# The linear attention's first 32 slots issued inside the last loop of the third layer's experts

## The chip, the cores and the metric

One NeuronCore of one Trainium2 chip runs the whole program in one launch. The metric is the device time in microseconds (us) from the first to the last instruction of an execution, as the median of three runs.

## What is computed

The reference is a decoder of four layers, each of three sublayers (attention, cross attention, a feed-forward part), on x of 16 x 256 tokens with 128 features, in float32. Each sublayer adds its result to x and layer-normalises. Two neighbouring sublayers matter here. The third layer's feed-forward part ends in a mixture of experts: `y = zeros.at[tok].add(ye * gate)` and then `x = layernorm(x + y)`. The fourth layer's attention is linear attention:

```python
q, k = relu(q), relu(k)
z = 1 / (einsum('bhd,bhdn->bhn', k.sum(-1), q) + eps)
context = einsum('bhdn,bhen->bhde', v, k)
out = einsum('bhde,bhen->bhdn', context, q) * z
x = layernorm(x + out @ w_proj.T + b_proj)
```

## The kernel before, in words

The 4096 token rows are cut in 8 chunks of 512 rows (4 tiles of 128). X holds the rows, XT their transpose (features on partitions). Each stage is a class with one method per engine; the program calls them stage by stage, so the order of an engine's work is the order of the calls, and engines meet through semaphores alone. Stage 9 is `CappedExperts`, stage 10 `LinearAttention`, stage 11 `WideCross` (the fourth layer's cross attention).

**The end of CappedExperts** is a loop over the 8 chunks, one turn each. Per turn: ScalarE (ACT) scales the second expert's rows, "gates" (L3162); GpSimd (POOL) adds them to X (L3081); VectorE (DVE) adds the first expert's rows (L3258), takes the moments (L378, L382) and a seed of the root (L485 to L489); POOL refines the root in 12 small steps (`newton`, L496 to L502); DVE normalises the chunk of the turn before (L406); TensorE (PE) transposes it (`pe_turn`, L453); ACT copies it out of PSUM bank 7 into XT (L460).

**LinearAttention** runs 47 slots, four to a chunk. With k as chunk and b as batch row (two to a chunk), the four slots of chunk k hold on PE: slot 4k: k and v of row 2k (`pe_kv`, L4014), context of row 2k-1 (L4042), transposes of row 2k-4 (L4090), output projection of chunk k-3 (`pe_out`, L348); slot 4k+1: q (L4000) and the outputs of row 2k-2 (L4064); slot 4k+2: k and v, context, transposes of the next rows, and the transposes of chunk k-4 (L453); slot 4k+3: outputs. DVE holds in the same slots the masked copy of the context (L4050, L4052), the division (L4072 to L4079), in slot 4k the residual with moments and seed of chunk k-3 (L362, L378, L382, L485 to L489) and in slot 4k+3 its normalisation (L406). ACT copies what PE made (L4007, L4025, L4026, L4098, L460). POOL sets a column of ones (L4032), refines the root in slot 4k+1 (L496 to L502) and adds the bias to X in slot 4k+2 (L342).

**What sets the order.** In slots 0 to 11 no residual is due, since the output projection of chunk 0 is in slot 12. From slot 40 on WideCross is led in: its setup on PE (L4258) begins in slot 40 and needs weights and, at the first `pe_g` (L4309), a block-diagonal context tile `ct`. POOL clears `ct` (L4496) in slot 1. The DMA queue of SyncE (SP) waits for stage 9's end, loads WideCross's weights, waits for the cleared `ct`, loads the context (L4224), writes 11 MB of zeros for the fourth layer's experts (L3726), waits for stage 10's end and loads the fourth layer's router weights (L184).

Every engine starts LinearAttention with `self.prev.done(e)`: it waits for the last normalised and the last transposed chunk of stage 9.

Of the kernel before, what the change touches and what calls it, by code (L numbers as in the profile page):

```python
# [304 lines left out]
class Tail:  # L305
# [4 lines left out]

    def __init__(self, K, kind, W, g=None, turned=True, bank=7, out=None):
        self.K, self.kind, self.W, self.g, self.turn, self.bank = K, kind, W, g, turned, bank
        n = 16 if kind == "rms" else 8
        own, twice = kind == "own", kind in ("rms", "keep")
        self.biased = K.ev("x_biased", 0 if own or W["ob"] is None else 8)
        self.out = out or K.ev("out_proj", 0 if own else 8)
        self.rr = K.ev("residual", 0 if own else 8)
        self.seed = K.ev("root_seed", n)  # L320
        self.root = K.ev("root", n)
        self.x = K.ev("x_ready", 8)
        self.square = K.ev("square", 8 * (kind == "keep"))

        self.rows_out = None

        self.rows_in = None
        self.scaled = K.ev("rms_scaled", 8 * twice)
        self.turned = K.ev("x_turned", 8 * turned)
        self.xt = K.ev("xt_ready", 8 * turned)  # L330

    def done(self, e):
        e.wait_ge(*self.x.at(7))
# [2615 lines left out]
class CappedExperts:  # L2949
# [7 lines left out]
    def __init__(self, K, prev, W, G, ahead):  # L2957
        self.K, self.prev, self.W, self.G, self.ahead = K, prev, W, G, ahead
        sk, big = K.SKB, K.BIG
        self.WT = [sk[:, 512 * x:512 * x + 512] for x in range(8)]  # L2960
        self.XE = [sk[:, 4096 + 640 * h:4736 + 640 * h] for h in range(2)]
        self.HX = sk[:, 5376:7936].rearrange("p (u i) -> p u i", u=16)
        self.YT = [sk[:, 7936 + 640 * h:8576 + 640 * h] for h in range(2)]
        self.XG = [sk[:, 9216 + 128 * a:9344 + 128 * a] for a in range(10)]
        self.YR = [sk[:, 10496 + 128 * a:10624 + 128 * a] for a in range(10)]
        self.zeros = sk[:, 11776:11904]
        self.ZZ = [sk[:, 11904 + 512 * i:12416 + 512 * i] for i in range(2)]

        self.YY = [(big if c < 6 else sk)[:, 1024 * (c % 6):1024 * (c % 6) + 1024].rearrange("p (t k d) -> p t k d", t=4, k=2)
                   for c in range(8)]  # L2970

        self.HB = big[:, 0:4096].rearrange("p (t e b) -> p t e b", t=32, e=8)
        self.HA = big[:, 4096:6656].rearrange("p (t e a) -> p t e a", t=32, e=8)
        self.pos, self.b, self.a, self.scan = (big[:, 7168 + 256 * i:7424 + 256 * i] for i in range(4))
        at = 8192

        def take(n):
            nonlocal at
            at += n
            return big[:, at - n:at]  # L2980
        self.prod, self.tmp = take(80), take(256)
        self.list, self.src, self.dst, self.empty, self.away = (take(10) for _ in range(5))
        self.own, self.p2 = take(8), take(2)
        self.itb, self.ita = take(16), take(10)
        self.tokens = prev.tokens = (take(32), take(32))
        self.GK = take(64)
        assert at <= 9240
        nc = K.nc
        self.XS = nc.dram_tensor("L2_rows", (4096, 128), F32).ap()
        self.YS = nc.dram_tensor("L2_results", (8192 + 1280, 128), F32).ap()  # L2990
        self.loaded = K.ev("expert_in0", 1, 16 * 16)
        self.zero, self.zeroed = K.ev("gap_zero", 1), K.ev("gaps_zeroed", 1, 16)
        self.scanned, self.based = K.ev("dispatch_mask", 1), K.ev("dispatch_count", 1)
        self.is_a, self.hot_a, self.hot_b = K.ev("dispatch_read", 2), K.ev("rank_sum", 2), K.ev("rank_gt", 2)
        self.listed, self.idx = K.ev("dispatch_blocks", 1), K.ev("dispatch", 2)
        self.gathered = K.landings("gathered", 4, 10, 1)

        self.turned = K.ev("block_turned", 20)
        self.xe = K.ev("expert_x", 10)
        self.up, self.hidden = K.ev("expert_up", 16), K.ev("expert_h_dve", 16)  # L3000
        self.dn, self.yt = K.ev("expert_down", 4), K.ev("expert_h_act", 4)
        self.yr = K.ev("expert_acc", 10)
        self.scattered = K.ev("scattered", 1, 160)
        self.landed = K.landings("block_in", 8, 8, 1)
        self.gated, self.added, self.summed = K.ev("gate_weights", 8), K.ev("gate_x", 8), K.ev("gather_sum", 8)
        self.tail = Tail(K, "own", W)

    def done(self, e):
        self.tail.done(e)
# [48 lines left out]
    def pool(self, e):  # L3058
        K = self.K
# [19 lines left out]
        for c in range(8):  # L3079
            e.wait_ge(*self.gated.at(c))  # L3080
            e.tensor_tensor(K.xc(c), K.xc(c), self.ZZ[c % 2].rearrange("p (a b) -> p a b", a=4), ALU.add).then_inc(*self.added.inc())  # L3081
            if c > 0:
                self.tail.pool_root(e, c - 1)
        self.tail.pool_root(e, 7)

    def pe(self, e):
        K, W = self.K, self.W
# [15 lines left out]
        self.pe_results(e, 0)  # L3103
        self.pe_experts(e, 1)
        self.pe_results(e, 1)
        for c in range(8):
            self.tail.pe_turn(e, c)

    def pe_rows(self, e, h):
        K = self.K  # L3110
# [38 lines left out]
    def act(self, e):  # L3149
# [7 lines left out]
        for c in range(8):  # L3157
# [4 lines left out]
                k = e.activation(self.ZZ[c % 2][:, 128 * i:128 * i + 128], self.YY[c][:, i, 1, :], ACT.Copy, bias=0.0,  # L3162
                                 scale=self.GK[:, 32 + 4 * c + i:33 + 4 * c + i])
            k.then_inc(*self.gated.inc())
            if c >= 3:
                self.tail.act_turn(e, c - 3)
        for c in range(5, 8):
            self.tail.act_turn(e, c)

    def act_rows(self, e, h):  # L3170

# [73 lines left out]
    def dve(self, e):  # L3245
# [7 lines left out]
        for c in range(8):  # L3253
# [8 lines left out]
            self.tail.dve_moments(e, c)  # L3262
            if c > 0:
                self.tail.dve_norm(e, c - 1)
        self.tail.dve_norm(e, 7)


class RouterWeights:
# [703 lines left out]
class LinearAttention:  # L3972
# [127 lines left out]

    def pe(self, e):
        self.prev.done(e)
        e.wait_ge(*self.W.at)
        for s in range(47):
            if s % 4 == 1 and s < 32:
                self.pe_q(e, s // 4)
            if s % 2 == 0 and s < 32:
                self.pe_kv(e, s // 2)
            if s % 2 == 0 and 0 <= s - 2 < 32:
                self.pe_context(e, (s - 2) // 2)  # L4110
            if s % 2 == 1 and 0 <= s - 5 < 32:
                self.pe_outputs(e, (s - 5) // 2)
            if s % 2 == 0 and 0 <= s - 8 < 32:
                self.pe_turn(e, (s - 8) // 2)
            if s % 4 == 0 and 0 <= s - 12 < 32:
                c = (s - 12) // 4
                self.tail.pe_out(e, c, self.K.OT[c % 2], self.ot.at(2 * c + 1))
            if s % 4 == 2 and 0 <= s - 18 < 32:
                self.tail.pe_turn(e, (s - 18) // 4)
            if self.next is not None and s >= 40:  # L4120
                self.next.pe_lead(e, s - 40)

    def act(self, e):
        self.prev.done(e)
        for s in range(47):
            if s % 4 == 1 and s < 32:
                self.act_q(e, s // 4)
            if s % 2 == 0 and s < 32:
                self.act_kv(e, s // 2)
            if s % 2 == 0 and 0 <= s - 8 < 32:  # L4130
                self.act_turn(e, (s - 8) // 2)
            if s % 4 == 2 and 0 <= s - 18 < 32:
                self.tail.act_turn(e, (s - 18) // 4)
            if self.next is not None and s >= 40:
                self.next.act_lead(e, s - 40)

    def dve(self, e):
        self.prev.done(e)
        for s in range(47):
            if s % 2 == 0 and 0 <= s - 2 < 32:  # L4140
                self.dve_context(e, (s - 2) // 2)
            if s % 2 == 1 and 0 <= s - 5 < 32:
                self.dve_outputs(e, (s - 5) // 2)
            if s % 4 == 0 and 0 <= s - 12 < 32:
                self.tail.dve_residual(e, (s - 12) // 4)
            if s % 4 == 3 and 0 <= s - 15 < 32:
                self.tail.dve_norm(e, (s - 15) // 4)
            if self.next is not None and s >= 40:
                self.next.dve_lead(e, s - 40)

    def pool(self, e):
        self.prev.done(e)
        e.wait_ge(*self.W.at)
        for s in range(47):
            if s % 2 == 0 and s < 32:
                self.pool_one(e, s // 2)
            if s == 1 and self.next is not None:
                self.next.pool_zero(e)
            if s % 4 == 2 and 0 <= s - 6 < 32:
                self.tail.pool_bias(e, (s - 6) // 4)  # L4160
            if s % 4 == 1 and 0 <= s - 13 < 32:
                self.tail.pool_root(e, (s - 13) // 4)

    def sp(self, e):
        pass
# [344 lines left out]
def program(nc, A, out, stop=STOP):  # L4510
    ctx = ExitStack()
    with ctx:
# [38 lines left out]
        s8.logits = g9 if stop > 9 else None  # L4551
        s8.rows_to = s9 if stop > 9 else None
        s10 = LinearAttention(K, s9, W[10])
        s11 = WideCross(K, s10)
        room = Room([K.GG[:, :]] + [t[:, :] for t in K.OT] + [v[:, :, :].rearrange("p a b -> p (a b)") for v in K.VA]
                    + [K.BIG[:, 8192:10520]])
# [213 lines left out]
```

## Time and profile before

| | |
|---|---|
| median of 3 runs (lowest, highest) | 4222.4 us (4222.11, 4224.95) |
| the profiled execution's own time | 4230.51 us |
| its span, first to last instruction | 4228.7 us |
| share of the span busy: PE, DVE, ACT, POOL | 77%, 66%, 49%, 28% |
| mean granted clock of PE, as a share of full speed | 0.864 |

Times in rows are microseconds from the start of the span. In a line of the timeline the first number is the start, the second the length of the merged piece, "x4" the number of instructions in it; in brackets stands how long the engine had waited and for whom. Successive pieces on PE overlap a little, because matmuls are pipelined. A granted clock of 0.50 is 1.2 GHz, of 1.00 2.4 GHz.

### The profile page before, as it was taken

What the parts mean: (1) busy time and instruction counts of PE and PEld (TensorE: products, weight loads), DVE (VectorE), ACT (ScalarE), POOL (GpSimd) and SP (SyncE); (2) the same over time, 40 slices, a digit from 0 to 9 for tenths busy, and PEclk for the clock granted to TensorE, in tenths of its full rate; (3) what the DMA queues carried; (4) which work ended last, traced back from release to release, by engine and by line L of the source; (5) the groups of instructions that cost most, each with busy time, mean ns of one, the idle gap of its engine ahead of it and who ended that gap; (6) DMA issues with size and microseconds to landing.
All of it is one profiled execution on the core that took longest, in us unless ns stands there. A gap on an engine that the chain in (4) does not pass through costs nothing. (4 is left out here: it accounts for less than half of the span.)

```text
span 4228.7 us, 91869 instructions
## 1 busy us (share of the span) xinstructions
PE 3255.0 (77%) x33230; PEld 2231.0 (53%) x33230; DVE 2781.5 (66%) x7659; ACT 2073.2 (49%) x4656; POOL 1175.5 (28%) x2276
## 2 busy tenths in 40 slices
PE   6886888796888676867888888677875488779881
PEld 2443555463555345854555555344544356569871
DVE  5884776264887574547787888477864669844453
ACT  2664666223443443535777777544640344346551
POOL 2322221012210233451101110253322420334555
PEclk9987999697998777977999999687985699889996
DMA  4423331033220321231212121423320510222322
GB/s 91 68 34 60 58 56 31 15 96 49 32 36 13 62 68 56 77 68 36 47 28 44 30 42 28 64 41 60 58 67 26 158 34 1 75 70 88 88 82 63
DMA packets 321188, 232.56 MB, mean 55 GB/s; under 512 B 45975, under 2 KB 305668, under 8 KB 320560
## 3 DMA queue, kind: packets, MB, share of 16 engines
q1 hardware_dynamic: 306948, 199.40, 23.1%
q0 software_dynamic: 12928, 26.50, 2.1%
q8 instruction: 269, 4.41, 0.4%
q14 instruction: 179, 1.47, 0.1%
q10 hardware_dynamic: 864, 0.79, 0.1%
HBM read 69.21 MB, written 55.63 MB: 30 GB/s over the span
## 5 line engine op out<-in xcount | busy, mean ns | idle before, releaser
L1412 ACT ACTIVATE PT<-ps 128x512 f32<-128x512 f32 (+1 forms) x1600 | 812.2, 560 | 375.0 <-PE ps L1348 276.5
L1362 DVE TENSOR_REDUCE M<-ps 128x2 f32<-128x512 f32 x1024 | 653.7, 682 | 144.5 <-PE ps L1348 118.0
L1314 PE MATMUL ps<-SKB 51*128 51x256 bf16 (+3 forms) x3584 | 408.5, 278 | 121.2 <-DVE M L1362 56.4
L1359 DVE TENSOR_REDUCE M<-ps 128x3 f32<-128x384 f32 x768 | 389.5, 548 | 125.6 <-PE ps L1348 67.7
L1505 PE MATMUL ps<-PT,VA 128*9 128x256 f32 (+1 forms) x7168 | 451.5, 371 | 1.4 <-ACT PT L1412 1.2
L3882 ACT ACTIVATE SKB<-ps,SKB 128x128 f32<-128x128 f32 x1032 | 294.6, 371 | 280.7 <-PE ps L3800 194.8
L1452 PE MATMUL ps<-SKB 53*128 53x256 bf16 (+3 forms) x3584 | 354.6, 269 | 81.4 <-DMA SKB<-MT 61.4
L1348 PE MATMUL ps<-tri,idh 64*128 64x128 bf16 x5120 | 385.3, 222 | 0.0
L3946 DVE COPY SKB<-SKB 128x1028 f32 (+1 forms) x258 | 185.7, 720 | 292.2 <-PE ps L3809 176.7
L1314 PEld LDWEIGHTS ps<-SKB 51*128 51x128 bf16 (+1 forms) x3584 | 128.7, 96 | 387.7 <-DVE M L1362 153.6
L3809 PE MATMUL ps<-SKB 128*128 128x128 f32 x2064 | 289.4, 285 | 27.6 <-ACT SKB L3882 22.0
L3800 PE MATMUL ps<-SKB 128*128 128x128 f32 x2064 | 294.1, 289 | 0.0
L1348 PEld LDWEIGHTS ps<-tri,idh 64*128 64x128 bf16 x5120 | 270.5, 98 | 28.7
L3809 PEld LDWEIGHTS ps<-SKB 128*128 128x128 f32 x2064 | 264.7, 201 | 34.2 <-ACT SKB L3882 26.5
L3715 POOL DMA_INDIRECT L_sorted_rows<-XT,GG x192 | 196.4, 1023 | 282.0 <-DVE SKB L3953 122.1
L649 POOL TENSOR_TENSOR FF<-FF,HH 128x512 f32<-128x512 f32 (+1 forms) x118 | 128.5, 1089 | 511.8 <-ACT HH L638 511.7
L3800 PEld LDWEIGHTS ps<-SKB 128*128 128x128 f32 x2064 | 269.3, 204 | 0.5
L496 POOL TENSOR_TENSOR NW<-NW 128x4 f32<-128x4 f32 x336 | 69.6, 207 | 689.4 <-DVE NW L489 634.6
L1505 PEld LDWEIGHTS ps<-PT,VA 128*9 128x9 f32 x7168 | 155.8, 91 | 165.4 <-issue 35.2
L3775 POOL DMA_INDIRECT PT<-L_sorted_results,GG x192 | 194.6, 1014 | 159.5 <-DVE X L3914 84.7
L1452 PEld LDWEIGHTS ps<-SKB 53*128 53x128 bf16 (+1 forms) x3584 | 156.5, 97 | 127.8 <-DMA SKB<-MT 70.9
L727 PE MATMUL ps<-idf,TV 128*128 128x128 f32 x1088 | 183.4, 294 | 50.4 <-ACT TV L718 15.8
(501 smaller groups left out, 6254.5 us busy)
## 6 DMA issues: line engine op xcount, KB each, us to landing
SKB<-HH SPq DMA_DIRECT2D x1212, 64.0 KB
SKB<-HH SPq DMA_DIRECT2D x576, 32.0 KB
PT<-L_sorted_rows SPq DMA_DIRECT2D x258, 64.0 KB
L_sorted_results<-SKB SPq DMA_DIRECT2D x258, 64.0 KB
SKB<-in_L3f_w SPq DMA_DIRECT2D x32, 256.0 KB
L_sorted_rows<-TV SPq DMA_DIRECT2D x2, 4032.0 KB, 29.3
SKB<-scratch SPq DMA_DIRECT2D x2, 2048.0 KB, 11.1
SKB<-in_L1f_w SPq DMA_DIRECT2D x16, 256.0 KB
```

The costliest lines, as they stand in the source:

```text
L1314: k = e.matmul(self.mx_bank(m + i)[:, o:o + n], K.QS[self.set(c)][64 * i:64 * i + rows, s, 256 * bb + 128 * qt:256 * bb + 128 * qt + 128], ...
L1348: return e.matmul(blocks[:, :, 64 * sub:64 * sub + 64], K.idh[sub][part, :], tri, start=False, stop=sub == 1)
L1359: k = e.tensor_reduce(K.M3[n % 2][:, hh, 0:3], mx[:, 0:384].rearrange("p (a k) -> p a k", a=3), axis=AX.X, op=ALU.max)
L1362: k = e.tensor_reduce(K.M3[n % 2][:, hh, 0:2], mx.rearrange("p (a k) -> p a k", a=2), axis=AX.X, op=ALU.max)
L1412: e.activation(K.PT[:, x % 4, n * i:n * i + n], self.st_bank(x, i)[:, 0:n], ACT.Exp, bias=0.0, scale=self.scale).then_inc(*self.exp.inc())
L1452: k = e.matmul(self.st_bank(x, i)[:, 256 * kt:512 - lo if kt else 256], k1, q1, start=kt == 0, stop=plain and kt == 1)
L1505: k = e.matmul(K.PS[32 * i:32 * i + 9, 6, 256 * g + lo:256 * g + 256], K.VA[self.set(c)][:, (2 * bb + kt) * 16 + 8 * (i % 2) + 2 * j + i / ...
L3715: e.indirect_dma_start(self.XS[h], bass.IndirectOffsetOnAxis(ap=D.IDX[:, col:col + 1], axis=0), K.XT[:, 128 * t:128 * t + 128], None).then ...
L3775: e.indirect_dma_start(self.YG[i % 8], None, self.YS[h], bass.IndirectOffsetOnAxis(ap=D.IDX[:, q:q + 1], axis=0)).then_inc(*self.gathered. ...
L3800: k = e.matmul(K.PS[:, 2 + m % 2, 128 * hc:128 * hc + 128], self.WT[m % 3][:, 128 * hc:128 * hc + 128], self.XC[m % 3], start=True, stop=True)
L3809: k = e.matmul(K.PS[:, 4 + m % 2, 0:128], self.HB[m % 3][:, hc, :], self.WT[m % 3][:, 512 + 128 * hc:640 + 128 * hc], start=hc == 0, stop= ...
L3882: k = e.activation(self.HB[n % 3][:, hc, :], K.PS[:, 2 + n % 2, 128 * hc:128 * hc + 128], self.func, bias=self.WT[n % 3][:, 1024 + hc:1025 ...
```

## The change

The loops over 47 slots become methods for one slot (`pe_slot`, `act_slot`, `dve_slot`, `pool_slot`). CappedExperts gets a pointer to LinearAttention and issues its slots 0 to 31 by fours from the turns of its own last loop; LinearAttention's own methods issue slots 32 to 46. PE's slot 4k waits for chunk k's transpose, and POOL's bias for the transposes having read the chunk. The experts' tail counts on semaphores of its own, because both tails are now open at once. The clearing of `ct` moves from slot 1 to just ahead of slot 32. Nothing is computed otherwise.

```diff
# Tail.__init__
+        seed, root, x, x_turned, xt = (("tv", "tv_turned", "mx_free", "mb_turned", "mt") if ahead else
+                                       ("root_seed", "root", "x_ready", "x_turned", "xt_ready"))
...
# CappedExperts.__init__
-        self.tail = Tail(K, "own", W)
+        self.tail = Tail(K, "own", W, ahead=True)
+        self.next = None
...
# CappedExperts.pool, loop over c
             if c > 0:
                 self.tail.pool_root(e, c - 1)
+            if c > 1 and self.next:
+                self.follow(self.next.pool_slot, e, c - 2)
         self.tail.pool_root(e, 7)
+        for c in range(6, 8 if self.next else 6):
+            self.follow(self.next.pool_slot, e, c)
...
# CappedExperts.pe
-        for c in range(8):
-            self.tail.pe_turn(e, c)
+        for c in range(9):
+            if c < 8:
+                self.tail.pe_turn(e, c)
+            if c > 0 and self.next:
+                self.follow(self.next.pe_slot, e, c - 1)
+
+    def follow(self, slot, e, c):
+        for s in range(4 * c, 4 * c + 4):
+            slot(e, s)
...
# CappedExperts.act
-            if c >= 3:
-                self.tail.act_turn(e, c - 3)
-        for c in range(5, 8):
-            self.tail.act_turn(e, c)
+            if c >= 2:
+                self.tail.act_turn(e, c - 2)
+            if c >= 3 and self.next:
+                self.follow(self.next.act_slot, e, c - 3)
+        for c in range(6, 9):
+            if c < 8:
+                self.tail.act_turn(e, c)
+            if self.next:
+                self.follow(self.next.act_slot, e, c - 1)
...
# CappedExperts.dve, loop over c
             if c > 0:
                 self.tail.dve_norm(e, c - 1)
+            if c > 1 and self.next:
+                self.follow(self.next.dve_slot, e, c - 2)
         self.tail.dve_norm(e, 7)
+        for c in range(6, 8 if self.next else 6):
+            self.follow(self.next.dve_slot, e, c)
...
# LinearAttention (act and dve in the same way)
     def pe(self, e):
         self.prev.done(e)
-        e.wait_ge(*self.W.at)
-        for s in range(47):
+        for s in range(32, 47):
+            self.pe_slot(e, s)
+
+    def pe_slot(self, e, s):
+        if s == 0:
+            e.wait_ge(*self.W.at)
+        if s % 4 == 0 and s < 32:
+            e.wait_ge(*self.prev.tail.xt.at(s // 4))
...
     def pool(self, e):
         self.prev.done(e)
-        e.wait_ge(*self.W.at)
-        for s in range(47):
+        if self.next is not None:
+            self.next.pool_zero(e)
+        for s in range(32, 47):
+            self.pool_slot(e, s)
...
         if s % 4 == 2 and 0 <= s - 6 < 32:
+            e.wait_ge(*self.prev.tail.turned.at((s - 6) // 4))
             self.tail.pool_bias(e, (s - 6) // 4)
...
# program
         s10 = LinearAttention(K, s9, W[10])
+        s9.next = s10
```

## Rows read from the trace of the kernel before

**Rows 1.** Windows: length, busy of PE, PEld, DVE, ACT, POOL, PE clock, DMA share, GB/s.
```profile
3290.90:3338.50 47.60, 8.70 (x32) 5.74 (x32) 37.75 (x152) 14.50 (x40) 31.47 (x104) 0.50 0.23 72
3338.50:3354.20 15.70, 15.64 (x80) 12.71 (x81) 5.97 (x26) 6.96 (x19) 4.84 (x11) 0.89 0.99 241
3354.20:3397.10 42.90, 35.50 (x212) 29.61 (x211) 34.88 (x140) 15.75 (x39) 18.24 (x74) 0.91 0.76 228
3308.20:3397.10 88.90, 58.75 (x318) 47.34 (x319) 65.05 (x265) 30.37 (x76) 43.94 (x158) 0.77 0.54 153
```

**Rows 2.** Timeline of DVE in the experts' last turns.
```profile
3297.60 1.14 DVE L3258 SCALAR_TENSOR_TENSOR X<-SKB,X 128x128 f32<-128x128 f32 x4
...
3300.52 0.17 DVE L489 TENSOR_SCALAR NW<-NW 128x4 int32<-128x4 int32 x1
3301.14 2.03 DVE L406 TENSOR_SCALAR X<-X,MV,RSD 128x128 f32<-128x128 f32 x4 [0.45 <-POOL RSD L502]
...
3307.08 1.11 DVE L406 TENSOR_SCALAR X<-X,MV,RSD 128x128 f32<-128x128 f32 x4
```

**Rows 3.** Timeline of PE in the last turns, the first slots and after one wait.
```profile
3308.33 1.09 PE L453 MATMUL ps<-idf,X 128*128 128x128 f32 x4 [3.92 <-DVE X L406]
...
3338.56 2.05 PE L4014 MATMUL ps<-WB,XT 128*128 128x256 f32 x4 [0.73 <-issue]
3340.40 1.77 PE L4000 MATMUL ps<-XT,WB 128*128 128x512 f32 x2
3342.00 1.03 PE L4014 MATMUL ps<-WB,XT 128*128 128x256 f32 x4
3342.86 0.61 PE L4042 MATMUL ps<-PT 128*128 128x129 f32 x4
...
3345.51 0.65 PE L4064 MATMUL ps<-PT,FF 128*128 128x144 f32 x4
...
3361.42 0.68 PE L4042 MATMUL ps<-PT 128*128 128x129 f32 x4 [1.91 <-POOL PT L4032]
...
3362.16 1.72 PE L348 MATMUL ps<-WB,OT 128*128 128x128 f32 x8
...
3419.47 1.10 PE L4309 MATMUL ps<-SKB 128*128 128x256 f32 x4 [0.75 <-issue]
```

**Rows 4.** Timeline of ACT, one chunk's copy into XT.
```profile
3304.44 0.60 ACT L460 ACTIVATE XT<-ps 128x512 f32<-128x512 f32 x1 [7.30 <-PE ps L453]
```

**Rows 5.** Timeline of DVE in one chunk's slots, and the start of slot 32.
```profile
3372.19 0.68 DVE L362 TENSOR_TENSOR RR<-ps,X 128x512 f32<-128x512 f32 x1
...
3374.78 0.18 DVE L4072 TENSOR_SCALAR PT<-ps 128x32 f32<-128x32 f32 x1
...
3378.25 2.06 DVE L406 TENSOR_SCALAR X<-RR,MV,RSD 128x128 f32<-128x128 f32 x4 [1.10 <-POOL RSD L502]
3380.25 0.27 DVE L4050 TENSOR_TENSOR PT<-ps,hm 128x128 f32<-128x128 f32 x1
...
3397.14 0.28 DVE L4050 TENSOR_TENSOR PT<-ps,hm 128x128 f32<-128x128 f32 x1
```

**Rows 6.** Timeline of POOL: the clearing of `ct`, one root and the bias behind it.
```profile
3338.76 1.80 POOL L4496 MEMSET SKB<- 128x2048 f32 x1
...
3374.95 0.20 POOL L496 TENSOR_TENSOR NW<-NW 128x4 f32<-128x4 f32 x1 [3.77 <-DVE NW L489]
...
3378.02 0.20 POOL L502 TENSOR_TENSOR RSD<-NW 128x4 f32<-128x4 f32 x1
...
3378.20 1.26 POOL L342 TENSOR_TENSOR X<-X,WB 128x512 f32<-128x512 f32 x1
```

**Rows 7.** Timeline of SP's queue: the zeros and the router's first weight.
```profile
3343.47 28.40 SPq L3726 DMA_DIRECT2D L_sorted_rows<-TV  x3
3464.95 0.35 SPq L184 DMA_DIRECT2D WB<-in_L3f_key  x1
```

**Rows 8.** DMA issues of that stretch: the context, KB, us from issue to landing.
```profile
SKB<-in_ctxT SPq DMA_DIRECT2D x2, 256.0 KB, 7.6
```

More of the change, by code:

```diff
@@ L305, with __init__ @@
 class Tail:
-    def __init__(self, K, kind, W, g=None, turned=True, bank=7, out=None):
+    def __init__(self, K, kind, W, g=None, turned=True, bank=7, out=None, ahead=False):
         self.K, self.kind, self.W, self.g, self.turn, self.bank = K, kind, W, g, turned, bank
@@ L319, in __init__ @@
         self.rr = K.ev("residual", 0 if own else 8)
-        self.seed = K.ev("root_seed", n)
-        self.root = K.ev("root", n)
-        self.x = K.ev("x_ready", 8)
+        seed, root, x, x_turned, xt = (("tv", "tv_turned", "mx_free", "mb_turned", "mt") if ahead else
+                                       ("root_seed", "root", "x_ready", "x_turned", "xt_ready"))
+        self.seed = K.ev(seed, n)
+        self.root = K.ev(root, n)
+        self.x = K.ev(x, 8)
         self.square = K.ev("square", 8 * (kind == "keep"))
@@ L328, in __init__ @@
         self.scaled = K.ev("rms_scaled", 8 * twice)
-        self.turned = K.ev("x_turned", 8 * turned)
-        self.xt = K.ev("xt_ready", 8 * turned)
+        self.turned = K.ev(x_turned, 8 * turned)
+        self.xt = K.ev(xt, 8 * turned)
     def done(self, e):
@@ L4102, in pe @@
         self.prev.done(e)
-        e.wait_ge(*self.W.at)
-        for s in range(47):
[L4105 to L4121, printed above, removed]
+        for s in range(32, 47):
+            self.pe_slot(e, s)
@@ new lines, in pe_slot @@
+    def pe_slot(self, e, s):
[3 more added lines that the diff above has]
+            e.wait_ge(*self.prev.tail.xt.at(s // 4))
+        if s % 4 == 1 and s < 32:
+            self.pe_q(e, s // 4)
+        if s % 2 == 0 and s < 32:
+            self.pe_kv(e, s // 2)
+        if s % 2 == 0 and 0 <= s - 2 < 32:
+            self.pe_context(e, (s - 2) // 2)
+        if s % 2 == 1 and 0 <= s - 5 < 32:
+            self.pe_outputs(e, (s - 5) // 2)
+        if s % 2 == 0 and 0 <= s - 8 < 32:
+            self.pe_turn(e, (s - 8) // 2)
+        if s % 4 == 0 and 0 <= s - 12 < 32:
+            c = (s - 12) // 4
+            self.tail.pe_out(e, c, self.K.OT[c % 2], self.ot.at(2 * c + 1))
+        if s % 4 == 2 and 0 <= s - 18 < 32:
+            self.tail.pe_turn(e, (s - 18) // 4)
+        if self.next is not None and s >= 40:
+            self.next.pe_lead(e, s - 40)
@@ L4123, in act @@
     def act(self, e):
         self.prev.done(e)
-        for s in range(47):
[L4126 to L4135, printed above, removed]
+        for s in range(32, 47):
+            self.act_slot(e, s)
@@ L4137, in dve, with act_slot @@
+    def act_slot(self, e, s):
+        if s % 4 == 1 and s < 32:
+            self.act_q(e, s // 4)
+        if s % 2 == 0 and s < 32:
+            self.act_kv(e, s // 2)
+        if s % 2 == 0 and 0 <= s - 8 < 32:
+            self.act_turn(e, (s - 8) // 2)
+        if s % 4 == 2 and 0 <= s - 18 < 32:
+            self.tail.act_turn(e, (s - 18) // 4)
+        if self.next is not None and s >= 40:
+            self.next.act_lead(e, s - 40)
     def dve(self, e):
         self.prev.done(e)
[L4139 to L4149, printed above, removed]
+        for s in range(32, 47):
+            self.dve_slot(e, s)
@@ L4151, in pool, with dve_slot @@
+    def dve_slot(self, e, s):
+        if s % 2 == 0 and 0 <= s - 2 < 32:
+            self.dve_context(e, (s - 2) // 2)
+        if s % 2 == 1 and 0 <= s - 5 < 32:
+            self.dve_outputs(e, (s - 5) // 2)
+        if s % 4 == 0 and 0 <= s - 12 < 32:
+            self.tail.dve_residual(e, (s - 12) // 4)
+        if s % 4 == 3 and 0 <= s - 15 < 32:
+            self.tail.dve_norm(e, (s - 15) // 4)
+        if self.next is not None and s >= 40:
+            self.next.dve_lead(e, s - 40)
     def pool(self, e):
@@ L4152, in pool @@
         self.prev.done(e)
-        e.wait_ge(*self.W.at)
[L4154 to L4162, printed above, removed]
+        if self.next is not None:
+            self.next.pool_zero(e)
@@ L4164, in sp, with pool_slot @@
+        for s in range(32, 47):
+            self.pool_slot(e, s)
+    def pool_slot(self, e, s):
+        if s == 0:
+            e.wait_ge(*self.W.at)
+        if s % 2 == 0 and s < 32:
+            self.pool_one(e, s // 2)
+        if s % 4 == 2 and 0 <= s - 6 < 32:
+            e.wait_ge(*self.prev.tail.turned.at((s - 6) // 4))
+            self.tail.pool_bias(e, (s - 6) // 4)
+        if s % 4 == 1 and 0 <= s - 13 < 32:
+            self.tail.pool_root(e, (s - 13) // 4)
     def sp(self, e):
```

## The prediction

> **What bounds the kernel now.** I read the busy share of each engine by windows first, then the timelines of DVE, PE, ACT and POOL over the same stretch, then SP's queue. In the last turns of the experts PE has 8.70 us of work in 47.60 and a granted clock of 0.50, its lower level; DVE is busy for 37.75 us [rows 1]. DVE bounds that part: a turn is adds, moments and seed (3.09 us from 3297.60 to 3300.69) and a normalisation of 1.11 us, in turn with POOL's root [rows 2]. In slots 0 to 11 it is the other way round: PE is busy for 15.64 of 15.70 us at 0.89, DVE for 5.97 [rows 1]. From slot 12 on DVE leads again with 34.88 of 42.90 us [rows 1]: the stretch has five turns (8.6 us each), and in the one shown 8.5 us pass from one residual to where the next stands [rows 5]. So the two stages look made for each other in one place only, where PE's 15.7 us could lie beside the experts' DVE work. From the end of the normalisation of chunk 1 (N1; 3307.08 + 1.11 = 3308.2 [rows 2]) to DVE's first work of slot 32 (3397.14 [rows 5]) there are 88.9 us, of which DVE is busy for 65.05 [rows 1]. Before N1 no order changes but ACT's, which takes a turn's transposed copy ahead of the next gates; I cost that at 0 to 0.6 us, half a POOL addition, and take 0.
>
> **What the new order makes wait.** This is the step on which all hangs. DVE issues the slots of chunk k right behind the normalisation of chunk k+1 (call its end N, time 0). PE issues the same slots behind the transposes of chunk k+1, which wait for N. Neither is a chunk ahead of the other: at N PE has nothing prepared, and DVE's first work in these slots is on what PE makes now. Once PE is through, it waits at the next transposes for DVE's next N. What was two overlapped engines becomes a relay, eight times.
>
> **One full turn, step by step (k = 3 to 6, where a residual is due).** PE starts 0.14 us after N (3308.33 against 3308.19) and transposes for 1.09 us: 1.23 [rows 2, 3]. ACT's copy takes 0.60 [rows 4], done by 1.9, beside PE. In the experts' turns PE's clock is at its lower level, and it is so still 1.8 us into the first slots: k and v took 1.84 us start to start (3338.56 to 3340.40), against 0.86 later (3342.00 to 3342.86) [rows 3]. So the clock was back 3.4 us after PE took up unbroken work; after a wait of only 1.91 us it fell too, and the output projection took 1.72 us [rows 3]. PE will wait far longer than that in each turn, so I take the slow figures up to the output projection: k and v to 3.07, the context at twice its 0.45 to 3.95, transposes to 4.35, the output projection (1.72 less 0.2 of overlap) to 5.85. DVE's residual can start at 5.9; besides that it had 0.45 us of context to copy. From there the old turn holds [rows 5, 6]: residual to seed 2.6 us (3372.19 to 3374.78): 8.5; divisions and context to 10.9; the root on POOL from 3374.95 to 3378.22, so 3.44 after the seed: 11.95; the normalisation 2.0 us (3378.25 to 3380.25): 14.0. POOL meanwhile does the bias (1.26 us) and only then the gate addition of the next chunk (the same 128x512 addition; 1.26): 14.5. DVE's next turn waits for that addition: adds, moments and seed 3.09: 17.6; the root behind the addition ends at 17.9; normalisation 1.11: **N to N 19.0 us**. Before, the same work was 8.6 us of slots and 6.0 of turn (47.60 by eight).
>
> **The other turns**, by the same durations. k = 0: transposes 1.23, k and v 3.07, q (1.6) 4.7, k and v 5.7, context 6.3, DVE's copy 6.7, and 3.09 + 1.11 of the next turn: 10.9. k = 1: context 3.95, q 5.2, outputs (0.65 [rows 3], less overlap) 5.7, k and v 6.6, context 7.05, outputs 7.65, DVE's division (1.0) 8.7, and 4.2: 12.9. k = 2 has two pairs of transposes more: 13.6. k = 3 and 4: 19.0 each. k = 5 ends with the last root, which stands behind the bias on POOL: 13.25 + 3.3, normalisation 1.1: 17.7. k = 6 ends at 14.0, as there is no turn behind it; k = 7 has no transposes ahead of it and takes 8.4. **Sum 115.5 us against 88.9: 26.6 us longer.**
>
> **The moved and hidden work.** The clearing of `ct` took 1.80 us [rows 6] beside an idle DVE; now it comes behind POOL's last bias, some 1.3 us into slot 32, where the next seed is due only at 3.0, so POOL delays nothing; if DVE's residual is held up by it, up to 1.8 us. SP's context load waits for the clearing: issued at 1.4, on its way 7.6 us [rows 8] plus an issue of 1.3, there at 10.3 after the start of slot 32. The first reader, `pe_g`, stood 22.3 us behind that start (3419.47 less 3397.14 [rows 3, 5]): 12 us of cover, so 0. The zeros' issue holds SP for 28.40 us behind that and the queue's next entry came at 3464.95, 67.8 us behind slot 32 [rows 7]: 0 too. WideCross's weights still go at the end of stage 9, 20 us ahead of slot 32 by my sum. The added waits (eight on PE for the transposed chunk, eight on POOL) stand behind work already done, the first by the order of the engines, the second by a chunk: 0; behind POOL's stand the root and the next gate addition, for which DVE waits, but only if they bind.
>
> **A rule weighed.** A normalisation beside one POOL addition took 2.03 us instead of 1.11 [rows 2], 0.9 more, and in the full turn two such additions now follow each other. The Trainium skill, "SBUF — State Buffer", section "SBUF: two separate sides", says that DVE and GpSimd take turns at a shared port pair by an exclusive lock for a whole instruction, the loser being blocked. By that rule a normalisation could wait out both additions and end at 15.3 instead of 14.0; as the next adds start at 14.5 anyway, the sum would be 1.6 us more over the two turns concerned. The trace agrees for one addition and has no case of two in a row; I stay with the row.
>
> **Bounds of the sum.** The open term is PE's clock. If it were at its upper level from each turn's first transposes, the residual could start at about 3.4 (2.5 us less, in four turns) and k = 0 to 2 would each be 2.3 to 2.4 shorter: 17 us less, +9.5. All eight transposes in the old turns show the lower level [rows 1, 3], so this end is far. If it never rose within a turn, the outputs and contexts of a full turn would come about 2 us later than DVE wants them (four times 2), and k = 1 and 2 some 2.5 to 3 later: +40. I take +26.6, nearest to the rows of the first slots.
>
> **The sum.** The profiled execution took 4230.5 us, 1.8 more than its span; with the change 4257.1. The median of the runs is 8.1 below that execution, so I set the change against the median: 4222.4 + 26.6 = **4249**. A run of this kernel tells 0.2% (8.4 us) from no change.
>
> **The rivals.**
> *The overlap holds (faster).* If PE ran ahead inside a turn, so that DVE never waited at its head, DVE would be the bound: 65.05 us of work [rows 1] at the share that it reached in slots 12 to 31 (34.88 of 42.90, 0.81) is 80 us, 9 less: **4213**; with no wait left at all, 24 less, 4198. For it speaks that DVE idles for 24 of the 88.9 us. Against it: the order lets PE begin a chunk only at the N at which DVE does. It decides at the head of the turns: if DVE stood there for less than about 2 us instead of 5.9, the seven turns would lose nothing.
> *The two cancel (same).* The head of the turns costs about 3.8 us less in each of seven turns than I sum (PE at its upper level, and POOL's bias and addition not in the way of DVE): 4222, within 8.4. It needs both, and the first alone is against the rows.
> *PE stays cold (slower still).* The +40 above: 4262. For it: PE would have 7 to 9 us of work in 19. It decides where the granted clock does not return by the output projection.
>
> **How the numbers follow.** The relay, with any clock: 0.74 (slower). The overlap holds: 0.15. They cancel: 0.11. The likeliest case has its own range of 4232 to 4262, the two ends of the clock; with the case of no change the range is 4216 to 4264, leaving out the overlap and little above.
>
> **What would show it.** Right: DVE's adds (L3258) lie 11 to 14 us apart for chunks 3 to 5 and 19 for the last two, where they were at most 6; ahead of the residual (L362) or the first context copy DVE waits some 4 to 6 us for PE in each turn; PE's transposes still take 1.09; the zeroing and SP's context load come late and nobody waits for them; slot 32 starts on DVE near 3424. Wrong: DVE's longest waits are for POOL's root or gates rather than PE, or slot 32 starts before 3397.

## The result and the profile after

The changed kernel takes 4244.77 us (median of 8 runs, 4240.48 to 4252.52) against 4223.68 us (8 runs) before: 1.0053 times as long, 95% interval 1.0042 to 1.0064, that is 18 to 27 us. The profiled execution took 4252.67 us, its span 4250.9.

In each fence below the line numbers are those of the kernel whose trace it shows. The changed file is a little longer than the one of before, so that L406 of before is L409, L3258 is L3279, L362 is L365, L4050 is L4075, L342 is L345 and L3081 is L3085. The whole loss lies in the stretch that the prediction summed. The window of the changed kernel from the end of the normalisation of chunk 1 (N1) to DVE's first work of slot 32 answers to the last of [rows 1]:

```profile
3306.25:3420.63 114.38, 64.04 (x324) 54.53 (x324) 66.77 (x266) 31.90 (x81) 41.88 (x157) 0.78 0.05 15
```

114.4 us instead of 88.9, 25.5 more, with DVE as busy as before (66.77 against 65.05 us): it does the same work and stands still for 47.6 us instead of 24. Of that, the waits for PE in its rows add up to 36.3 us, against 13.8 before; those for POOL to 7.9, against 6.3. Where it stands still is in its timeline: the first turn with slots, one full turn (k = 3), and the end of the stretch.

```profile
3304.19 2.06 DVE L409 TENSOR_SCALAR X<-X,MV,RSD 128x128 f32<-128x128 f32 x4
...
3311.82 0.29 DVE L4075 TENSOR_TENSOR PT<-ps,hm 128x128 f32<-128x128 f32 x1 [5.57 <-PE ps L4067]
...
3324.24 3.14 DVE L3279 SCALAR_TENSOR_TENSOR X<-SKB,X 128x128 f32<-128x128 f32 x4
...
3341.76 1.11 DVE L409 TENSOR_SCALAR X<-X,MV,RSD 128x128 f32<-128x128 f32 x4
...
3346.71 0.29 DVE L4075 TENSOR_TENSOR PT<-ps,hm 128x128 f32<-128x128 f32 x1 [3.84 <-PE ps L4067]
...
3348.26 0.69 DVE L365 TENSOR_TENSOR RR<-ps,X 128x512 f32<-128x512 f32 x1 [1.19 <-PE ps L351]
...
3354.27 3.02 DVE L409 TENSOR_SCALAR X<-RR,MV,RSD 128x128 f32<-128x128 f32 x4 [1.10 <-POOL RSD L505]
3357.21 1.13 DVE L3279 SCALAR_TENSOR_TENSOR X<-SKB,X 128x128 f32<-128x128 f32 x4
...
3360.29 1.11 DVE L409 TENSOR_SCALAR X<-X,MV,RSD 128x128 f32<-128x128 f32 x4
...
3416.95 3.75 DVE L409 TENSOR_SCALAR X<-RR,MV,RSD 128x128 f32<-128x128 f32 x4 [1.10 <-POOL RSD L505]
3420.63 0.28 DVE L4075 TENSOR_TENSOR PT<-ps,hm 128x128 f32<-128x128 f32 x1
```

The waits for PE at the head of a turn (5.57; 3.84 and 1.19) are where the slots of a chunk begin behind a normalisation. The same turn on PE shows the relay from the other side: it waits for DVE, starts at half speed (granted clock 0.50 from 3343.01 to 3346.90, 1.00 from 3348.00 on), is through 8.6 us later, and waits again.

```profile
3343.01 1.09 PE L456 MATMUL ps<-idf,X 128*128 128x128 f32 x4 [5.35 <-DVE X L409]
3343.89 1.91 PE L4039 MATMUL ps<-WB,XT 128*128 128x256 f32 x4
3345.60 1.07 PE L4067 MATMUL ps<-PT 128*128 128x129 f32 x4
...
3346.89 1.33 PE L351 MATMUL ps<-WB,OT 128*128 128x128 f32 x8
...
3350.94 0.66 PE L4089 MATMUL ps<-PT,FF 128*128 128x144 f32 x4
3361.54 1.09 PE L456 MATMUL ps<-idf,X 128*128 128x128 f32 x4 [9.95 <-DVE X L409]
```

The third thing in DVE's rows is longer instructions: adds of 3.14 us, normalisations of 3.02 and 3.75, where 1.13 and 1.11 are what they take alone. POOL's timeline has what lay beside the last two: two 128x512 additions in the full turn, an addition and two clearings at the end.

```profile
3354.22 1.26 POOL L345 TENSOR_TENSOR X<-X,WB 128x512 f32<-128x512 f32 x1
3355.44 1.26 POOL L3085 TENSOR_TENSOR X<-X,SKB 128x512 f32<-128x512 f32 x1
...
3416.90 1.26 POOL L345 TENSOR_TENSOR X<-X,WB 128x512 f32<-128x512 f32 x1
3418.11 0.20 POOL L3745 MEMSET TV<- 128x128 f32 x1
3418.25 1.81 POOL L4538 MEMSET SKB<- 128x2048 f32 x1
```

What was moved on SP's queue hides as forecast. The context's issue ends 0.7 us behind slot 32's start (3420.63), its landing takes 4.1 us, and the reader (`pe_g`) stands at 3441.43, 21 us behind that start; the zeros' issue is over at 3445.9, and the router's weights go at 3486.93, 66.3 us behind slot 32, where it was 67.8 [rows 7].

```profile
3420.08 1.28 SPq L4266 DMA_DIRECT2D SKB<-in_ctxT  x2
3421.41 24.44 SPq L3751 DMA_DIRECT2D L_sorted_rows<-TV  x3
3486.93 0.34 SPq L184 DMA_DIRECT2D WB<-in_L3f_key  x1
```

### The profile page after: what moved, and what is told of

The parts are those of the page before. It is cut to its first block and busy times, and to the rows that moved or that the text cites. A ratio compares the mean times of both kernels' runs of the same rounds, so it can differ in the third digit from the quotient of the medians.

```text
span 4250.9 us, 91877 instructions
## 1 busy us (share of the span) xinstructions
PE 3257.5 (77%) x33230; PEld 2234.8 (53%) x33230; DVE 2783.3 (65%) x7659; ACT 2072.5 (49%) x4656; POOL 1174.0 (28%) x2276
```

## The experiments

The yardstick in all of them is the stretch from N1 to DVE's first work of slot 32. It is read in one profiled execution each, so that a difference of about 1 us in it says little (a wait for PE with the same work ahead of it was 5.57 us in one execution and 6.79 in another). It agrees with what the runs say of the whole kernel, where the ratio comes from 8 or 12 runs. The two experiments that are not in the table, on the clearing and on the bias made short, ran once each, and only their rows are read.

| kernel | stretch, us | more than before | ratio to before | 95% interval |
|---|---|---|---|---|
| before | 88.9 | | 1 | |
| the change | 114.4 | 25.5 | 1.0053 | 1.0042 to 1.0064 |
| PE kept at work | 103.0 | 14.0 | 1.0032 | 1.0021 to 1.0043 |
| only slots 0 to 11 | 99.0 | 10.1 | 1.0020 | 1.0010 to 1.0030 |
| PE a chunk ahead | 85.4 | -3.5 | 0.9991 | 0.9978 to 1.0003 |
| and the gates earlier | 78.5 | -10.4 | 0.9974 | 0.9961 to 0.9987 |
| and the bias moved | 78.9 | -10.0 | 0.9985 | 0.9972 to 0.9998 |

**PE a chunk ahead.** DVE and POOL issue a chunk's slots one turn later than PE; both tails can then be open at once, so the experts' tail gets tiles of its own for moments and roots.

```diff
# CappedExperts.dve (pool in the same way)
-            if c > 1 and self.next:
-                self.follow(self.next.dve_slot, e, c - 2)
+            if c > 2 and self.next:
+                self.follow(self.next.dve_slot, e, c - 3)
         self.tail.dve_norm(e, 7)
-        for c in range(6, 8 if self.next else 6):
+        for c in range(5, 8 if self.next else 5):
# Tail.__init__: BS, MV, NW, RSD taken from the idle M3 where ahead
```

> The changed kernel with PE one chunk ahead: DVE and POOL issue the linear attention's slots one turn later than PE does (chunk c-3 in turn c), and the experts' tail keeps its moments and roots in tiles of its own, so that both tails can be open. Measured from the end of the normalisation of chunk 1 to DVE's first work of slot 32 (88.9 us before, 114.4 us with the change). Theory 'relay' (DVE stands at the head of each turn because PE starts a chunk at the same normalisation): the waits of DVE for PE of 3.5 to 5.6 us at the head of a turn go, the stretch is 78 to 84 us, the kernel 5 to 11 us faster than before. Rival 'too much in one turn' (POOL's two roots and additions and DVE's two tails in one turn are what lengthens it): the waits go but turns 5 to 7 stay near 17 to 18 us, the stretch above 100. Rival 'clock' (only PE's lower clock costs): the stretch changes little, above 105, since PE still pauses in each turn.

In this kernel's timeline of DVE (L374 is the residual, L3288 the adds, L418 the normalisation), the residuals begin with no wait:

```profile
3306.55 2.06 DVE L418 TENSOR_SCALAR X<-X,M 128x128 f32<-128x128 f32 x4
...
3315.41 0.29 DVE L4084 TENSOR_TENSOR PT<-ps,hm 128x128 f32<-128x128 f32 x1 [2.65 <-PE ps L4076]
...
3318.22 1.14 DVE L3288 SCALAR_TENSOR_TENSOR X<-SKB,X 128x128 f32<-128x128 f32 x4 [2.45 <-POOL X L3094]
...
3342.26 0.68 DVE L374 TENSOR_TENSOR RR<-ps,X 128x512 f32<-128x512 f32 x1
...
3393.98 0.28 DVE L4084 TENSOR_TENSOR PT<-ps,hm 128x128 f32<-128x128 f32 x1
```

The stretch is 85.4 us, 29 less than with the change, and only the order and the tiles that it needs differ; DVE's waits for PE in it add up to 4.7 us instead of 36.3. That settles the relay against the rival 'too much in one turn': a full turn, residual to residual, is 13.3 us (3342.26 to 3355.60) with the same two tails in it, where it was 17.8 (3348.26 to 3366.09). The rival 'clock' takes the next experiment as well, because PE's clock changed with the order: its mean over the stretch is 0.86 here and was 0.78. The stretch misses my 78 to 84 by 1.4 us, and the third row shows a reason: DVE waits 2.45 us (and 1.40 two turns on) for POOL's gate addition, which waits for ACT's gates, and those stand behind ACT's slots of the turn before. What I had taken as done in time was not, once PE and DVE were. For the whole kernel a gain over before is not shown: the interval, 0.9978 to 1.0003, holds 1.

**PE kept at work.** The change, and matmuls of no use into PSUM bank 7 while PE would wait; the next transposes overwrite them.

```diff
             if c > 0 and self.next:
                 self.follow(self.next.pe_slot, e, c - 1)
+                for _ in range((0, 14, 26, 16, 36, 34, 28, 0, 0)[c]):
+                    e.matmul(K.pj_take(e)[:, 0:128], K.idf[:, :], K.idf[:, :], start=True, stop=True)
```

> The changed kernel with 14 to 36 extra matmuls of the identity into PSUM bank 7 behind PE's slots of each turn, while PE would stand idle, overwritten by the next transposes; the result is not touched. Theory 'relay': the clock is a part only; with the upper clock at the head of a turn the waits of DVE there fall by 2 to 2.5 us in each of seven turns, the stretch from 114.4 to 98 to 102 us, still 9 or more above the 88.9 of before. Rival 'clock': it comes back to 90 or less.

PE's transposes take 0.63 us instead of 1.09, and in the same full turn DVE's two waits fall from 3.84 and 1.19 to 2.12 and 0.74 (L3120 is the added line):

```profile
3329.47 3.73 PE L3120 MATMUL ps<-idf 128*128 128x128 f32 x32
3334.98 0.63 PE L456 MATMUL ps<-idf,X 128*128 128x128 f32 x4 [1.78 <-DVE X L409]
```

```profile
3336.96 0.29 DVE L4077 TENSOR_TENSOR PT<-ps,hm 128x128 f32<-128x128 f32 x1 [2.12 <-PE ps L4069]
...
3338.07 0.69 DVE L365 TENSOR_TENSOR RR<-ps,X 128x512 f32<-128x512 f32 x1 [0.74 <-PE ps L351]
```

103.0 us, a little above my 98 to 102: the first turn with slots has nothing ahead of it to keep PE at work and kept its wait (5.96). From the second turn's transposes to 3394.00, where the last turn begins, PE's granted clock is 1.00, and those six turns are 1.4 to 2.7 us shorter each. So the clock is 11.4 of the 25.5 us, and 14 remain with PE at its upper level in all turns but the first; another 2 or 3 us there would not bring the stretch to 90, and the rival by which it is the clock alone falls.

**Only slots 0 to 11.** The same loops, but chunks 0 to 2 alone are given out, and the linear attention's own methods begin with slot 12.

```diff
-            if c > 1 and self.next:
+            if 1 < c < 5 and self.next:
                 self.follow(self.next.dve_slot, e, c - 2)
...
-        for s in range(32, 47):
+        for s in range(12, 47):
```

> Only slots 0 to 11 are issued inside the experts' last loop (chunks 0 to 2, no residual due in them); slots 12 to 46 come in the linear attention's own methods as before. Theory 'relay': the three turns cost 21 us more than they did and save the 15.7 us of the first slots, so that the stretch to slot 32 is 93 to 97 us, 4 to 8 above before. Rival 'only the turns with a residual cost': the first slots are hidden and the stretch is 74 to 82 us.

The stretch is 99.0 us, 10.1 longer than before: even the part that looked free, PE's 15.7 us without a residual, loses when it is issued in this order. I had 93 to 97. The three turns cost 21.6 us more than before, as I had it (21); but from the last normalisation to slot 32 the kernel saves 11.7 us and not 15.7. What I left out is the restart: at slot 12 DVE waits once more for a PE that begins behind its last normalisation.

```profile
3363.86 0.29 DVE L4068 TENSOR_TENSOR PT<-ps,hm 128x128 f32<-128x128 f32 x1 [5.01 <-PE ps L4060]
...
3365.89 0.69 DVE L365 TENSOR_TENSOR RR<-ps,X 128x512 f32<-128x512 f32 x1 [1.67 <-PE ps L351]
```

**The clearing moved.** The change, with `ct` cleared behind POOL's slot 24 instead of ahead of slot 32.

```diff
# CappedExperts.pool
         for c in range(6, 8 if self.next else 6):
-            self.follow(self.next.pool_slot, e, c)
+            for s in range(4 * c, 4 * c + 4):
+                self.next.pool_slot(e, s)
+                if s == 24 and self.next.next is not None:
+                    self.next.next.pool_zero(e)
...
# LinearAttention.pool
-        if self.next is not None:
-            self.next.pool_zero(e)
```

> The changed kernel with the clearing of the wide layer's context tile put behind POOL's slot 24, where DVE stands waiting for PE, instead of ahead of slot 32. If the clearing and POOL's bias held DVE's normalisation ahead of slot 32 (3.75 us there, 2.06 beside the bias alone), that normalisation takes 2.0 to 2.1 us and the stretch is 1.5 to 1.9 us shorter (112.5 to 113); if something else held it, it stays at 3.7.

```profile
3401.00 2.39 DVE L409 TENSOR_SCALAR X<-X,MV,RSD 128x128 f32<-128x128 f32 x4 [2.41 <-POOL RSD L505]
...
3422.91 2.06 DVE L409 TENSOR_SCALAR X<-RR,MV,RSD 128x128 f32<-128x128 f32 x4 [1.10 <-POOL RSD L505]
```

The normalisation ahead of slot 32 fell from 3.75 to 2.06 as expected, so it was the clearing that held it. But the stretch did not get shorter (3424.91 less 3309.11: 115.8 us): POOL reaches the clearing as soon as the experts' last root is done, which is when DVE starts the experts' last normalisation (2.39 instead of 1.11), and that gives 1.3 of the 1.7 us back. Of the 3.1 us above the 112.7 that I expected, 1.3 are that; of the rest 1.2 are in the first wait for PE, 6.79 us here against 5.57, with nothing changed ahead of it: single executions differ by so much. The last 0.6 us stay open.

**The bias made short.** The change, with POOL's bias addition cut to four columns of one tile; the bias is left out elsewhere, so that this kernel no longer computes the reference.

```diff
-            self.tail.pool_bias(e, (s - 6) // 4)
+            x = self.K.X[:, s - 6, 0:4]
+            e.tensor_tensor(x, x, self.W["ob"][:, 0:4], ALU.add).then_inc(*self.tail.biased.inc())
```

> The changed kernel with POOL's bias of the linear attention added to the first four columns of one tile only, which leaves out the bias elsewhere. By the exclusive port, the normalisations of 3.02 us (beside bias and gate addition) take 2.0 to 2.1, those of 2.06 (beside the bias) 1.1, and the last one of the stretch (3.75, beside bias and clearing) about 2.5 to 2.8; turns with a residual are 1 us shorter. If the normalisation is slow for another reason, such as its own wait for the root, the lengths stay.

The normalisations of k = 3, of k = 6 and of k = 7:

```profile
3358.55 2.21 DVE L409 TENSOR_SCALAR X<-RR,MV,RSD 128x128 f32<-128x128 f32 x4 [1.10 <-POOL RSD L505]
...
3409.91 1.12 DVE L409 TENSOR_SCALAR X<-RR,MV,RSD 128x128 f32<-128x128 f32 x4 [1.10 <-POOL RSD L505]
...
3417.93 2.68 DVE L409 TENSOR_SCALAR X<-RR,MV,RSD 128x128 f32<-128x128 f32 x4 [1.09 <-POOL RSD L505]
```

3.02 became 2.21, 2.07 became 1.12, 3.75 became 2.68: one 128x512 addition of POOL costs a DVE normalisation beside it 0.8 to 1.1 us, a second one as much again. I had 2.0 to 2.1 for the first of them, which kept 0.1 more. The turns with a residual are 0.8 to 1.0 us shorter if they are counted from the start of the residual; as a whole they differ by 0.2 to 1.9, because their heads vary. The hold is not in proportion to the work: in the kernel before, a step of the seed on 128x4 elements, which takes 0.17 us, took 1.11 beside a gate addition and ended with it (3306.96 and 3306.94).

```profile
3305.68 1.26 POOL L3081 TENSOR_TENSOR X<-X,SKB 128x512 f32<-128x512 f32 x1
3305.85 1.11 DVE L487 TENSOR_SCALAR NW<-NW 128x4 int32<-128x4 int32 x1
```

This is what the Trainium skill says in "SBUF — State Buffer", section "SBUF: two separate sides": DVE's instructions in a two-port mode or with two inputs in SBUF share a port pair with GpSimd, it is held for a whole instruction, and the other engine is blocked. The trace agrees: the small step stood until the addition was over, and four instructions in a row lost 0.8 to 1.1 us of the addition's 1.26.

**The version that beats the kernel before.** PE a chunk ahead, and two things more at once: ACT's gates a turn earlier, and the clearing behind the experts' last normalisation.

```diff
-        for c in range(8):
...
-            if c >= 2:
-                self.tail.act_turn(e, c - 2)
+        for c in range(3):
+            self.act_gates(e, c)
+        for c in range(2, 8):
+            self.tail.act_turn(e, c - 2)
+            if c < 7:
+                self.act_gates(e, c + 1)
             if c >= 3 and self.next:
                 self.follow(self.next.act_slot, e, c - 3)
```

> The version with PE one chunk ahead, and two things more: ACT makes the gates of a chunk one turn earlier, so that POOL's addition doesn't wait for it behind ACT's slots, and the wide layer's tile is cleared behind the experts' last normalisation. If what is left of the stretch (85.4 us) are DVE's waits for that addition (2.45 and 1.40 us) with the collisions behind them, and the 1.7 us of the clearing, it is 78 to 81 us and the kernel 0.15 to 0.3% faster than before; if the turns are bound by DVE and POOL's root chain alone, it stays at 83 to 85.

```profile
3297.21 2.06 DVE L418 TENSOR_SCALAR X<-X,M 128x128 f32<-128x128 f32 x4
...
3326.60 1.11 DVE L418 TENSOR_SCALAR X<-X,M 128x128 f32<-128x128 f32 x4
3327.62 0.29 DVE L4093 TENSOR_TENSOR PT<-ps,hm 128x128 f32<-128x128 f32 x1
...
3327.90 0.69 DVE L374 TENSOR_TENSOR RR<-ps,X 128x512 f32<-128x512 f32 x1
...
3377.78 0.28 DVE L4093 TENSOR_TENSOR PT<-ps,hm 128x128 f32<-128x128 f32 x1
```

At the head of the turn of k = 3 DVE now goes from the normalisation to the context's copy and the residual with no wait at all. The stretch is 78.5 us (3299.27 to 3377.78), and the kernel takes 0.9974 times the time of before (0.9961 to 0.9987; 4205.85 us against 4218.85, 12 and 23 runs): the overlap is worth having, once PE leads and the gates come in time. DVE's waits for the gate addition are gone, as is the hold by the clearing (1.7 us); how the 6.9 us against the version with PE ahead alone divide between the two was not measured apart.

**The bias moved.** On top of that, POOL adds the bias and sets the ones in slot 4k instead of 4k+2.

> As the version before it, and POOL adds the bias and sets the ones of a chunk's two rows ahead of the root instead of behind it. If it is POOL's 128x512 addition that stretches DVE's normalisation (1.11 us alone, 2.06 beside one, 3.02 beside two), each of the linear attention's normalisations takes about 1 us less, the stretch falls by 4 to 5 us more and the slots behind it by up to 3; if the addition costs DVE as much beside the residual and the moments, nothing changes.

78.9 us and 0.9985: nothing gained. The linear attention's normalisations of k = 3 and 4 did get 1 us shorter (2.04 and 1.12 us), but the moved additions cost as much where they came to lie: adds beside one took 2.15 us instead of 1.13, a step of the seed 1.18 instead of 0.20, and the experts' last normalisation 2.10 instead of 1.12. From k = 5 on the additions still lie beside the linear attention's normalisations (2.10 us), because ahead of the root of one chunk is right behind the root of the chunk before, with nothing of POOL's between them. What the bias would cost beside the residual is not shown, as no addition came to lie there.

## Why the prediction was right, and where it was off

**The mechanism** is the one forecast. DVE's order and PE's order meet at the same normalisation, and DVE's slots wait for what PE only then begins. Put a chunk between them and the loss is gone (the first experiment); leave them together and keep PE at its upper clock and 14 us of it stay (the second). Of the signs that the prediction named, DVE's adds lie 11 to 14.5 us apart for chunks 3 to 5 and 18.5 and 17.8 for the last two, DVE's wait for PE at the head is 3.6 to 5.6 us in seven turns, and PE's transposes take 1.09 in all heads but one (0.80 for k = 1). Slot 32 starts at 3420.6 instead of near 3424, since N1 came 1.9 us earlier and the sum was 1.1 too long. The rival by which the overlap holds was wrong for this order. Its place, the head of the turn, is where the version with PE ahead gains; that its 80 us for the stretch lie near the 78.5 of the last version is no proof of it, as that version moved the gates and the clearing too.

**The sum** was 115.5 us for the stretch; it measured 114.4. That it came so near is in part luck: the turns miss by up to 1.6 us either way, 6.8 us in all, and most of it cancels. By turns, from the ends of the normalisations in the trace after:

| | k=0 | 1 | 2 | 3 | 4 | 5 | 6 | 7 |
|---|---|---|---|---|---|---|---|---|
| forecast | 10.9 | 12.9 | 13.6 | 19.0 | 19.0 | 17.7 | 14.0 | 8.4 |
| measured | 10.0 | 14.1 | 12.5 | 18.5 | 17.8 | 17.6 | 13.8 | 10.0 |

- *PE's clock at the head.* I let the residual start 5.9 us behind N; it did at 5.4, 4.7, 6.0 and 5.7. The transposes took 1.09 in each of these four heads, as the old turns showed, and when the clock came back varied from turn to turn by some 2.5 us, which no row of before told.
- *Two POOL additions beside one normalisation.* I weighed the Trainium skill's rule against the row and stayed with the row: 2.0 us. It took 3.02; by the rule I had worked out 3.3, so the rule was the better guide. It cost little in the full turns, as the next adds had to wait for the second addition anyway: they began 0.5 us behind that addition's end. It cost 2.0 us where I had not looked: in the turn of k = 1 the adds took 3.14 us beside a bias and a gate addition, which is the 1.2 us of that turn and more.
- *The clearing of `ct`.* I wrote that POOL delays nothing by it and bounded the cost by 1.8 us at the residual. The place was wrong: it came beside the normalisation ahead of slot 32 and cost 1.7 us there (k = 7). I had asked whether POOL would be late, and not whom it would block.
- *The whole kernel.* The forecast was 26.6 us; the medians differ by 21.1, and the interval reaches from 18 to 27. The stretch alone grew by 25.5. In the two profiled executions N1 came 1.9 us earlier after the change and the way from slot 32 to the router's weights was 1.5 us shorter; whether that belongs to the change or to the scatter of single executions (the nine profiles have N1 between 3299 and 3309) stays open.

The moved DMAs, the added waits and PE's setup for the wide layer cost nothing that the rows show, as forecast: from slot 32 to `pe_g` it is 20.8 us, and was 22.3.

## What to carry to other kernels

When two stages are interleaved on engines that run in order, ask of each pair of engines which of them is ahead at the point where they meet. If both take up the same chunk behind the same event, the overlap becomes a relay, and each turn pays the whole latency. One chunk of lead for the producer, with the buffers that this takes, removed the loss here. Then follow the next input: ACT's gates were in time only as long as DVE was slow, and the kernel became faster than before only when they, too, came a turn earlier and the clearing had moved.

## What the runs showed of the hardware

- A 128x512 float32 addition on POOL (1.26 us) lengthened a DVE normalisation or addition of 1.1 us beside it by 0.8 to 1.1 us, and two in a row by 1.9 to 2.0. A DVE step on 128x4 elements beside one took 1.11 us instead of 0.17, and a POOL step beside DVE's adds 1.18 instead of 0.20 (3308.11 in the kernel before). A clearing of 128x2048 on POOL (1.8 us) counts too, with 1.3 to 1.7 us. The residual, which reads PSUM, took 0.69 us beside a clearing (3353.03 in the version that beats the kernel before); no row of these stretches has it beside an addition.
- At the heads of the turns PE stood at its lower level (transposes 1.09 us); only for k = 1, behind a wait of 4.64 us, did they take 0.80, with k and v slow behind them (1.91). It was back at the upper level some 3 to 6 us into the burst. Matmuls of no use ahead of a burst kept it at the upper level (granted clock 1.00 from 3329.47 to 3341.20, over a wait of 1.78 us) and were worth 11.4 us in this stretch.
